# Two attention blocks on eight cores: a third of the keys' work, a value projection and the shifts' projections take other places in the order of the work

## The chip, the cores and the metric

The kernel runs on all 8 cores of one Trainium2 chip. Each core takes 2 of the 16 batches and exchanges nothing with the others. The metric is the device time in microseconds (us) of one launch, by its slowest core; the median of three runs stands for the kernel.

## The reference, cut to what matters

Two blocks follow each other. Only the second one's attention is touched here.

```
# block 0: x1 = x + gate * routed(layernorm(x), attention of x to the context, anchor)    (56 rows a batch)
# block 1, for each batch, 16 heads of 8 columns, 56 queries, 1500 context rows:
h    = (ctx - mean(ctx)) / sqrt(var(ctx) + eps)           # by context row
xkv  = (1 + scale) * h + bias
k, v = split(xkv @ Wkv + bkv)                             # 1500 x 128 each
q    = ada_ln(x1) @ Wq + bq
out  = softmax(q k^T / sqrt(8)) v                         # by head
y    = x1 + out @ Wp + bp
```

## The kernel before, in words

Each engine (TensorE, VectorE, ScalarE, GpSimd, and SyncE, which issues the transfers) has one instruction list in its own order. The lists are written out by hand in `program` and are tied together by semaphores; a waiting instruction holds back all that stand behind it on its engine.

**Keys.** The 1500 context rows of a batch are cut into three chunks of 500 columns; `keys(b, c)` projects chunk c of batch b into a bank of PSUM (L472). VectorE multiplies it by the rows' inverse deviations, which frees the bank (`scale_keys`, L1089). Then each chunk is split into three bf16 parts whose sum is the float32 key. For batch 1 ScalarE makes the first part (`first_part`, L807), adds the shift (`whole`, L817) and later rounds the remainder to the second part (`second_part`, L812); GpSimd subtracts in between (`rest`, L369, and `third_part`, L362). A core's SyncE then copies the parts into the stationary layout `kst` (`copy_keys`, L318), where the parts of a window of two heads lie below each other: for a half of the windows three copies of part 0, two of part 1 and one of part 2. For batch 1 the order is: half 0 parts 0 and 1 (5 copies), half 1 parts 0 and 1 (5), half 0 part 2, half 1 part 2. Each part's copies wait for that part of all three chunks.

**Maxima.** For each window and chunk (48 in all, 24 a batch) TensorE multiplies a block of queries by 500 keys (`maxima`, L655) into one of three banks, and VectorE takes the maximum along the row (L1181). Six of these make a set of two windows. The negated maximum of a set (L1188) is split into two bf16 numbers, for set 0 on VectorE (L1194, L1196), for all later ones on GpSimd (`split_maxima`, L389, L391). TensorE transposes them (`spread_maxima`, L666) and ScalarE writes them as two more rows of the query block (`copy_maxima`, L776), so that the scores come out already shifted.

**Scores and values.** There are 48 units of 4 score products each (`scores`, L690), with ScalarE's exponential on each (L922). Units 0 to 5 use set 0, units 6 to 11 set 1, and so on; the set for unit n is spread at unit n - 2. Before unit 0 the first 8 maxima are issued (`FIRST`), after that one or two go ahead of each unit: maximum 24, the first of batch 1, goes ahead of the scores of unit 14. It waits for the six copies of batch 1's half 0 (`k_copied1_0`). Units are multiplied by the values in steps (`values`, L712); a group of 12 units ends with its sums (`sums`, L723), a reciprocal and a product on VectorE, and the output projection (`project`, L733). `value_projection(b, c)` (L480) makes the values of a chunk.

`BESIDE` lists at which unit the sums, projections and spreads go; `TURNS` and `APART` say which PSUM bank each of them and the keys' chunks use.

Of the kernel before, what the change touches and what calls it, by code (L numbers as in the profile page):

```python
# [27 lines left out]
NC = S // CH  # L28
# [33 lines left out]
FIRST = 2 * NC + 2  # L62
# [2 lines left out]
FREE_BANKS = UNITS - 8  # L65
VALUES_AFTER = (9, 13, 16)
VALUES_LAST = (9, 11, 12, 13)
SUM_AFTER, Y_AFTER, COPY_AT = 7, 12, 5
VALUES_COPY = range(6, 6 + TPC)
TAIL = 14  # L70
HV = NF * H + E
# [2 lines left out]
def columns(*parts):  # L74

    at, n = {}, 0
    for name, width in parts:
# [18 lines left out]
BESIDE = sorted([(7, 1, "yc", 0)]  # L96
                + [(SETS[k][3] - LEAD, 4, "m", k) for k in range(1, len(SETS))]
                + [(KT * g + KT + after, stage, name, g) for g in range(GROUPS)
                   for after, stage, name in ((SUM_AFTER, 2, "sum"), (Y_AFTER, 5, "y"))])


TURNS = (["Wqk", "bT"] + [f"cT{b}_{c}" for c in range(NC) for b in range(B)] + ["rT0", "ss", "kvc", "wc0"]
         + ["k0_0", "rT1", "k0_1", "k0_2", "wc1", "k1_0", "k1_1", "v1_0", "v1_1", "m0"]
         + ["yc" if name == "yc" else f"{name}{k}" for _, _, name, k in BESIDE])
APART = {"k1_2": 2, "v0_0": 5, "v0_1": 6, "v0_2": 3, "v1_2": 3}


def beside(n):
# [38 lines left out]
def program(nc, a, out):  # L147
    with ExitStack() as ctx:
# [186 lines left out]
        @block.gpsimd  # L335
        def _(pool):
            g = nc.gpsimd
            g.memset(q0T[:, :, :], 0.0).then_inc(sem("q0T_clear"), 1)
            pool.wait_ge(sem("q0T_clear"), 1)
            for h in range(2):  # L340
                g.memset(mask[h][0:SLOTS, :], float(h)).then_inc(sem("mask_filled"), 1)
            pool.wait_ge(sem("mask_filled"), 2)
            for h in range(2):
                g.memset(mask[h][0:SLOTS // 2, :], 1.0 - h).then_inc(sem("mask_ready"), 1)
            g.memset(qblk[:, :, :, :].bitcast(F32), 0.0).then_inc(sem("qblk_clear"), 1)
            g.memset(sel[:, :, :, :].bitcast(F32), 0.0).then_inc(sem("sel_clear"), 1)
            g.memset(selS[:, :, :], 0.0).then_inc(sem("selS_clear"), 1)
            pool.wait_ge(sem("e0_ready"), 1)
            for b in range(B):
                g.memset(kst[b][:, :, S:SW], 0.0).then_inc(sem("kst_padded"), 1)  # L350
                g.memset(v1[b][:, :, :, VS - 1:VS], 1.0).then_inc(sem("v1_set"), 1)
                g.memset(vs[b][:, KT * NW * VS:KT * NW * VS + VW - VS], 0.0).then_inc(sem("v1_set"), 1)
            pool.wait_ge(sem("loaded_A"), 16)
            pool.wait_ge(sem("sel_clear"), 1)
            for slot, part in enumerate(Q_PART):
                g.tensor_copy(sel[:, part, :, slot:SLOTS:len(Q_PART)], ident.rearrange("p (w r) -> p w r", w=NW)).then_inc(sem("sel_ready"), 1)

            def third_part(b, c):
                at = slice(c * CH, (c + 1) * CH)
                pool.wait_ge(*rest_of(b, c))  # L360
                pool.wait_ge(sem(f"kpart{b}_1"), c + 1)
                g.tensor_tensor(kpc[b][:, 2, at], kr[b][:, at], kpc[b][:, 1, at], ALU.subtract).then_inc(sem(f"kpart{b}_2"), 1)  # L362

            def rest(b, c):

                at = slice(c * CH, (c + 1) * CH)
                pool.wait_ge(sem(f"k{b}_whole"), c + 1)
                pool.wait_ge(sem(f"kpart{b}_0"), c + 1)
                g.tensor_tensor(kr[b][:, at], kr[b][:, at], kpc[b][:, 0, at], ALU.subtract).then_inc(rest_of(b, c)[0], 1)  # L369

            pool.wait_ge(sem("loaded_G"), 16)
            pool.wait_ge(sem("selS_clear"), 1)
            for h, lo, hi in ((0, 0, DH), (0, 2 * DH, VW), (1, DH, 2 * DH)):
                g.tensor_copy(selS[:, h, :].rearrange("k (w x) -> k w x", x=VW)[:, :, lo:hi],
                              pg[:, G_AT["sums"]].unsqueeze(2).broadcast_to((128, HW, hi - lo))).then_inc(sem("selS_ready"), 1)
            rest(1, 0)
            rest(1, 1)
            third_part(1, 0)
            rest(1, 2)
            pool.wait_ge(sem("nm_ready"), 1)  # L380
            third_part(1, 1)
            third_part(1, 2)

            def split_maxima(k):

                g, lo, windows, _ = SETS[k]
                at = slice(NW * (g // 2) + lo, NW * (g // 2) + lo + windows)
                pool.wait_ge(sem("nm_found"), k)
                nc.gpsimd.tensor_copy(nm_parts[:, at, 0], nm[:, at]).then_inc(sem("nm_first"), 1)  # L389
                pool.wait_ge(sem("nm_first"), k)  # L390
                nc.gpsimd.tensor_tensor(nm_parts[:, at, 1], nm[:, at], nm_parts[:, at, 0], ALU.subtract).then_inc(sem("nm_ready"), 1)  # L391

            for k in range(1, 4):
                split_maxima(k)
            pool.wait_ge(sem("x1_ready"), 1)
            pool.wait_ge(*been_read("yc"))
            for b in range(B):
                at = slice(b * T, b * T + T)
                g.tensor_scalar(xres[:, at], x1T[:, at], yc[:, b:b + 1], None, ALU.add).then_inc(sem("xres_ready"), 1)
            for k in range(4, len(SETS)):  # L400
                split_maxima(k)
# [3 lines left out]
        def _(pe):  # L405
# [223 lines left out]
                if w % 2:  # L629
                    last.then_inc(sem("qs_ready"), 1)  # L630
            keys(1, 1)
            keys(1, 2)


            def maxima(n):

                if n >= MAXIMA:
                    return
                w, c = divmod(n, NC)
                b, w = divmod(w, NW)  # L640
                if c == 0 and b == 0 and w % 2 == 0:
                    pe.wait_ge(sem(f"qblk_ready{w // 2}"), 1)
                if c == 0 and w % HW == 0:
                    pe.wait_ge(sem(f"k_copied{b}_{w // HW}"), 16 * len(K_PART))
                if maxima_bank(n) == 6:
                    pe.wait_ge(sem("qblk_ready1"), 1)
                if n == 0:
                    pe.wait_ge(sem("ones_loaded"), 16 * B)
                    pe.wait_ge(sem("kst_padded"), B)
                if n == 2:  # L650
                    pe.wait_ge(*been_read("k1_2"))
                before = [k for k in range(n) if maxima_bank(k) == maxima_bank(n)]
                if before:
                    pe.wait_ge(sem("a_free"), before[-1] + 1)
                mm(bank[maxima_bank(n)][:, 0:CH], qblk[:, b, w, :], kst[b][:, w, c * CH:(c + 1) * CH],  # L655
                   start=True, stop=True).then_inc(sem("a_full"), 1)
# [20 lines left out]
            def scores(n):  # L677
# [6 lines left out]
                    pe.wait_ge(sem("exp_done"), before[-1] + 1)  # L684
                elif n >= 2:
                    pe.wait_ge(sem("a_free"), MAXIMA)
                if n < 2:
                    pe.wait_ge(sem(f"qblk_ready{2 + n}"), 1)
                for t, w, j in products:
                    last = mm(score_bank(n)[:, j * W2:(j + 1) * W2], kst[b][:, w, t * KP:t * KP + KW], qblk[:, b, w, 0:W2],  # L690
                              start=True, stop=True)
# [50 lines left out]

            for k in range(FIRST):
                if k == FIRST - 1:
                    pe.wait_ge(*been_read("v0_2"))
                    value_projection(1, 2)
                    idle(1)
                    spread_maxima(0)
                maxima(k)
                if k == 1:  # L750
                    value_projection(1, 0)
                    value_projection(1, 1)
                    pe.wait_ge(sem("qblk_ready3"), 1)
                if 2 < k < FIRST - 1:
                    idle(1)
            stages = {"yc": lambda _: shift_projection(),
                      "m": spread_maxima, "sum": sums, "y": project}
            for n in range(UNITS + TAIL):
                for k in maxima_at(n):
                    maxima(k)  # L760
                if n < UNITS:
                    scores(n)
                for k in values_at(n):
                    values(k)
                for name, k in beside(n):
                    stages[name](k)


        @block.scalar
        def _(act):  # L770
# [112 lines left out]
            for half in range(2):  # L883
                n = 2 * half
# [15 lines left out]
            first_part(1, 1)  # L900
            whole(1, 1)
            second_part(1, 0)
            first_part(1, 2)
            whole(1, 2)
            copy_values(1, 0)
            copy_values(1, 1)
            second_part(1, 1)
            copy_maxima(0)
            second_part(1, 2)

            def copy_acc(g):
                act.wait_ge(sem("pv_done"), step_of(KT * g + KT - 1) + 1)
# [4 lines left out]
            for n in range(UNITS + TAIL):  # L917
                if n < UNITS:
                    act.wait_ge(sem("b_full"), n + 1)
                    if n >= NPROB:  # L920
                        act.wait_ge(sem("pv_done"), step_of(n - NPROB) + 1)
                    run(prob[n % NPROB], score_bank(n)[0:KP, 0:HW * W2], ACT.Exp).then_inc(sem("exp_done"), 1)  # L922
                if n in VALUES_COPY:
                    copy_values(1, 2, [n - VALUES_COPY[0]])
                for name, k in beside(n):
# [8 lines left out]
        def _(dve):  # L934
# [238 lines left out]
                last.then_inc(sem(f"qblk_ready{n}"), 1)  # L1173

            scale_keys(1, 1)
            scale_keys(1, 2)

            def reduce_scores(n):
                if n < MAXIMA:
# [3 lines left out]
            def set_maxima(k):  # L1183
# [2 lines left out]
                at = slice(NW * (g // 2) + lo, NW * (g // 2) + lo + windows)  # L1186
                dve.wait_ge(sem("a_free"), NC * at.stop)
                highest = v.tensor_reduce(nm[:, at], mx[:, at, :], AX.X, ALU.max, negate=True)  # L1188
                if k:
                    highest.then_inc(sem("nm_found"), 1)  # L1190
                    return
                chain(highest)
# [32 lines left out]

            for n in range(FIRST):
                pass_maxima(n)

            def value_shift():
                u = "yc"  # L1230
# [69 lines left out]
```

## Time and profile before

| | us |
|---|---|
| median of three runs | 98.31 |
| lowest, highest | 98.18, 107.31 |
| the profiled execution's own time | 98.45 |
| span of its slowest core (core 0) | 96.6 |
| TensorE busy in that span | 87.9 |
| VectorE busy | 67.5 |
| ScalarE busy | 58.0 |
| GpSimd busy | 16.7 |

The span is from the first to the last instruction of core 0; the remaining 1.85 us of the profiled time lie around it. All times of rows count from the start of the span of their own core. Busy shares are means over stages with different limits, so the change is read in its own stage, from the queries' blocks (about 44 us) to the first scores of batch 1 (about 64 us).

### The profile page before, as it was taken

To read this page: it belongs to the slowest core of one execution; us is meant where nothing else is said; L and a number is where in the kernel's file an instruction comes from. 1 tells how busy PE (TensorE), PEld (TensorE's weight loads), DVE (VectorE), ACT (ScalarE), POOL (GpSimd) and SP (SyncE) were. 2 spreads that over 40 slices of the span, in tenths; PEclk is the share of its full clock that TensorE was granted. 3 is DMA by queue.
4 is the path that set the end of the run, shared out by engine and by line. 5 is a ranking of instruction groups with operands and counts; after the bars stand their busy time and mean duration, and the time that the engine had idled before them with its cause. 6 is when DMAs were issued, how large, how long until landed. Compare 5 with 4: busy or idle time off the path is not lost.

```text
span 96.6 us, 2649 instructions; the slowest of 8 cores (94.5 to 96.6 us)
## 1 busy us (share of the span) xinstructions
PE 87.9 (91%) x1001; PEld 62.3 (65%) x1001; DVE 67.5 (70%) x204; ACT 58.0 (60%) x143; POOL 16.7 (17%) x49
## 2 busy tenths in 40 slices
PE   5978989999999998999998999999999999889940
PEld 1646436898978875977844457567766776668740
DVE  1456794879471898998979999977998799403030
ACT  5226442644005656769999899867675777577310
POOL 7400000000075200000595711040101010100000
PEclk9999999985999999999999999999999999999998
DMA  1989981089871275679929289800000000000000
GB/s 46 171 233 281 289 297 51 6 208 198 226 267 28 43 286 147 148 186 222 204 70 217 80 210 215 231 10 0 7 0 0 7 0 0 18 1 3 7 0 12
DMA packets 4697, 11.17 MB, mean 116 GB/s; under 512 B 1065, under 2 KB 1321, under 8 KB 4684
## 3 DMA queue, kind: packets, MB, share of 16 engines
q1 hardware_dynamic: 4684, 10.99, 44.1%
q8 instruction: 8, 0.13, 0.5%
q14 instruction: 5, 0.04, 0.1%
HBM read 6.31 MB, written 0.07 MB: 66 GB/s over the span
## 4 chain that ended last, share of the span: by engine, by line
PE 70%; DMA 8%; SPq 6%; DVE 5%; ACT 5%; issue 4%; POOL 0%; DVEq 0%; ACTq 0%
PE bank L712 11%; PE bank L655 9%; PE bank L690 9%; DMA pd<-D 8%; SPq L273 6%; PE bank L472 6%; PE bank L480 5%; PE bank L457 3%; DVE mx L1181 3%; PE bank L723 2%; PE bank L450 2%; PE bank L733 2%; PE bank L511 2%; PE bank L437 2%; PE bank L583 2%
## 5 line engine op out<-in xcount | busy, mean ns | idle before, releaser
L1181 DVE TENSOR_REDUCE mx<-bank 112x1 f32<-112x500 f32 x48 | 29.7, 671 | 3.5 <-PE bank L655 3.4
L690 PE MATMUL bank<-qblk,kst 98*128 98x112 bf16 x192 | 16.8, 213 | 1.2 <-ACT P0T L922 0.4
L655 PE MATMUL bank<-kst,qblk 98*128 98x500 bf16 x48 | 17.5, 378 | 0.3 <-DVE mx L1181 0.2
L690 PEld LDWEIGHTS bank<-qblk,kst 98*128 98x128 bf16 x192 | 12.4, 98 | 8.2 <-ACT qblk L776 2.3
L922 ACT ACTIVATE ctxT<-bank 125x448 f32<-125x448 f32 x18 | 9.0, 545 | 2.8 <-PE bank L690 2.6
L437 PE MATMUL bank<-warm 128*128 128x512 bf16 x22 | 7.9, 451 | 1.2 <-DVE warm L996 1.2
L712 PE MATMUL bank<-ctxT,vs 125*32 125x112 f32 x144 | 8.6, 262 | 0.0
L825 ACT ACTIVATE vs<-bank,rstd 125x128 f32<-125x128 f32 x24 | 7.0, 377 | 1.3 <-PE bank L480 1.3
L655 PEld LDWEIGHTS bank<-kst,qblk 98*128 98x128 bf16 x48 | 4.8, 102 | 4.3 <-issue 2.3
L922 ACT ACTIVATE pd<-bank 125x448 f32<-125x448 f32 x12 | 6.2, 545 | 2.0 <-PE bank L690 1.9
L712 PEld LDWEIGHTS bank<-ctxT,vs 125*32 125x32 f32 x144 | 6.5, 109 | 0.4
L776 ACT ACTIVATE ctxT<-bank 128x500 f32<-128x500 f32 x6 | 3.5, 588 | 4.9 <-PE bank L431 4.8
L480 PEld LDWEIGHTS bank<-wsc,ctxT 128*125 128x125 f32 x48 | 5.8, 188 | 0.7 <-issue 0.5
L472 PE MATMUL bank<-ctxT,wsc 128*128 128x500 f32 x12 | 6.1, 600 | 0.0
L922 ACT ACTIVATE P0T<-bank 125x448 f32<-125x448 f32 x9 | 4.7, 543 | 2.1 <-PE bank L690 2.1
L1203 DVE RECIPROCAL rsum<-bank 128x56 f32<-128x56 f32 x4 | 2.0, 504 | 5.6 <-PE bank L723 5.6
L480 PE MATMUL bank<-wsc,ctxT 128*125 128x128 f32 x48 | 5.9, 273 | 0.0
L369 POOL TENSOR_TENSOR kr<-kr,kpc 128x500 f32<-128x500 f32 x3 | 3.4, 1138 | 14.0 <-ACT kr L817 13.9
L712 PE MATMUL bank<-pd,vs 125*32 125x112 f32 x96 | 5.8, 262 | 0.0
L389 POOL CAST nm_parts<-nm 112x2 bf16<-112x2 f32 x7 | 1.3, 187 | 24.7 <-DVE nm L1188 24.7
L968 DVE BATCH_NORM_STATS2 st<-ctxn 125x6 f32<-125x128 f32 x24 | 5.0, 278 | 0.4 <-DMA ctxn<-ctx 0.4
L807 ACT ACTIVATE kpc<-kr,kc 128x500 bf16<-128x500 f32 x6 | 4.3, 709 | 0.9 <-DVE kr L1089 0.9
(207 smaller groups left out, 177.1 us busy)
## 6 DMA issues: line engine op xcount, KB each, us to landing
kst<-kpc SPq DMA_DIRECT2D x24, 187.5 KB, 3.3
rB<-r_scr SPq DMA_DIRECT2D x2, 750.0 KB, 6.0
ctxn<-ctx SPq DMA_DIRECT2D x6, 224.0 KB
pd<-D SPq DMA_DIRECT2D x1, 513.5 KB, 4.3
pe<-E SPq DMA_DIRECT2D x1, 512.0 KB, 8.2
pd<-D SPq DMA_DIRECT2D x1, 449.5 KB, 7.5
pf<-F SPq DMA_DIRECT2D x1, 449.5 KB, 8.8
pc<-C SPq DMA_DIRECT2D x1, 448.0 KB, 8.2
```

The lines of the kernel that those rows point to most:

```text
L273: sp.dma_start(dst, src).then_inc(sem(f"loaded_{name}"), 16)
L437: mm(bank[7][:, 0:512], warm[:, 0:128], warm[:, :], start=True, stop=True)
L472: fill(u, mm(turn_bank(u)[:, 0:CH], wsc[:, b, 0:H], ctxT[b][:, c * CH:(c + 1) * CH], start=True, stop=True))
L480: last = mm(turn_bank(u)[0:KP, j * H:(j + 1) * H], ctxT[b][:, t * KP:(t + 1) * KP], wsc[:, b, H:2 * H], start=True, stop=True)
L655: mm(bank[maxima_bank(n)][:, 0:CH], qblk[:, b, w, :], kst[b][:, w, c * CH:(c + 1) * CH], start=True, stop=True).then_inc(sem("a_full"), 1)
L690: last = mm(score_bank(n)[:, j * W2:(j + 1) * W2], kst[b][:, w, t * KP:t * KP + KW], qblk[:, b, w, 0:W2], start=True, stop=True)
L712: last = mm(accO[g % 2][at:at + VW, 0:W2], vs[b][:, (t * NW + w) * VS:(t * NW + w) * VS + VW], prob[n % NPROB][:, j * W2:(j + 1) * W2], st ...
L807: run(kpc[b][:, 0, at], kr[b][:, at], ACT.Identity, bias=kc[:, b:b + 1]).then_inc(sem(f"kpart{b}_0"), 1)
L825: last = run(v1[b][:, t, :, 0:16], turn_bank(u)[0:KP, j * H:(j + 1) * H].rearrange("p (w x) -> p w x", w=NW), ACT.Copy, scale=rstd[b][:, t ...
L922: run(prob[n % NPROB], score_bank(n)[0:KP, 0:HW * W2], ACT.Exp).then_inc(sem("exp_done"), 1)
L968: chain(v.bn_stats(st[b][:, t, :], ctxn[b][0:KP, t, :]))
L1181: v.tensor_reduce(mx[:, n // NC, n % NC:n % NC + 1], bank[maxima_bank(n)][0:W2, 0:CH], AX.X, ALU.max).then_inc(sem("a_free"), 1)
```

## The change

The third chunk of batch 1's keys is taken out of the stretch ahead of the maxima on all engines. On TensorE `keys(1, 2)` goes behind maximum 2, into bank 4 and not bank 2, and the value projections (1, 0), (1, 1) and (1, 2) go behind maximum 2, behind maximum 3 and behind the scores of unit 1. On VectorE its scaling goes behind maximum 5 and set 0. On ScalarE its first part goes behind the copy of set 0's shifts, `whole` behind exponential 0 and the second part behind exponential 3. On GpSimd its remainder goes behind the third part of chunk 1. The split of set 1 moves from GpSimd to VectorE. In the units' loop the shifts are spread ahead of the values of the same unit, and the sums and projection of group 2 stand at units 44 and 46, not 43 and 48.

```diff
-SUM_AFTER, Y_AFTER, COPY_AT = 7, 12, 5
+SUM_AFTER, Y_AFTER, COPY_AT = (7, 7, 8, 7), (12, 12, 10, 12), 5
+SECOND_AT = 3
-APART = {"k1_2": 2, "v0_0": 5, "v0_1": 6, "v0_2": 3, "v1_2": 3}
+APART = {"k1_2": 4, "v0_0": 5, "v0_1": 6, "v0_2": 3, "v1_2": 3}
 # GpSimd
             third_part(1, 0)
-            rest(1, 2)
             pool.wait_ge(sem("nm_ready"), 1)
             third_part(1, 1)
+            rest(1, 2)
             third_part(1, 2)
...
-            for k in range(1, 4):
+            for k in range(2, 4):
                 split_maxima(k)
 # TensorE
             keys(1, 1)
-            keys(1, 2)
...
-                if n == 2:
-                    pe.wait_ge(*been_read("k1_2"))
...
-                if n < 2:
-                    pe.wait_ge(sem(f"qblk_ready{2 + n}"), 1)
+                if n == 0:
+                    pe.wait_ge(*been_read("k1_2"))
+                if n == 1:
+                    pe.wait_ge(sem("qblk_ready3"), 1)
...
             for k in range(FIRST):
                 if k == FIRST - 1:
-                    pe.wait_ge(*been_read("v0_2"))
-                    value_projection(1, 2)
-                    idle(1)
                     spread_maxima(0)
                 maxima(k)
-                if k == 1:
+                if k == 2:
+                    pe.wait_ge(sem("qblk_ready2"), 1)
+                    keys(1, 2)
                     value_projection(1, 0)
+                if k == 3:
                     value_projection(1, 1)
                     pe.wait_ge(sem("qblk_ready3"), 1)
-                if 2 < k < FIRST - 1:
+                if 3 < k < FIRST - 1:
                     idle(1)
...
                 if n < UNITS:
                     scores(n)
+                if n == 1:
+                    pe.wait_ge(*been_read("v0_2"))
+                    value_projection(1, 2)
+                for name, k in beside(n):
+                    if name == "m":
+                        spread_maxima(k)
                 for k in values_at(n):
                     values(k)
                 for name, k in beside(n):
-                    stages[name](k)
+                    if name in stages:
+                        stages[name](k)
 # ScalarE
             second_part(1, 0)
-            first_part(1, 2)
-            whole(1, 2)
             copy_values(1, 0)
             copy_values(1, 1)
             second_part(1, 1)
             copy_maxima(0)
-            second_part(1, 2)
+            first_part(1, 2)
...
                     run(prob[n % NPROB], score_bank(n)[0:KP, 0:HW * W2], ACT.Exp).then_inc(sem("exp_done"), 1)
+                if n == 0:
+                    whole(1, 2)
+                if n == SECOND_AT:
+                    second_part(1, 2)
 # VectorE
             scale_keys(1, 1)
-            scale_keys(1, 2)
...
-                if k:
+                if k > 1:
                     highest.then_inc(sem("nm_found"), 1)
                     return
...
             for n in range(FIRST):
                 pass_maxima(n)
+                if n == 2 * NC - 1:
+                    scale_keys(1, 2)
```

## Rows read from the trace of the kernel before

**Rows 1.** Spans and mean granted TensorE clock of two cores.
```profile
core 0: 96.6 us, clock 0.980
core 2: 95.0 us, clock 0.998
```

**Rows 2.** Busy time by stretch, core 0: PE, PEld, DVE, ACT, POOL; clock; DMA share; GB/s.
```profile
50.00:60.00 10.00, 9.29 (x101) 5.76 (x102) 9.74 (x22) 9.27 (x25) 4.48 (x8) 1.00 0.69 170
60.00:70.00 10.00, 9.87 (x178) 6.53 (x171) 8.59 (x19) 7.36 (x17) 1.57 (x6) 1.00 0.26 67
```

**Rows 3.** VectorE in order of time, core 0: start, us, instructions, idle before them.
```profile
45.60 1.49 DVE L1089 TENSOR_TENSOR kr<-bank,rB 128x500 f32<-128x500 f32 x2
47.01 1.25 DVE L1181 TENSOR_REDUCE mx<-bank 112x1 f32<-112x500 f32 x2
48.80 2.44 DVE L1181 TENSOR_REDUCE mx<-bank 112x1 f32<-112x500 f32 x4 [0.54 <-PE bank L655]
51.67 0.17 DVE L1196 TENSOR_TENSOR nm_parts<-nm,nm_parts 112x2 bf16<-112x2 f32 x1
51.75 3.78 DVE L1181 TENSOR_REDUCE mx<-bank 112x1 f32<-112x500 f32 x6
55.64 3.60 DVE L1181 TENSOR_REDUCE mx<-bank 112x1 f32<-112x500 f32 x6
```

**Rows 4.** The chain that ended last: TensorE's keys, value projections and one maximum.
```profile
44.64 1.74 PE bank L472 x4
46.80 1.75 PE bank L480 x16
49.19 0.21 PE bank L655
```

**Rows 5.** ScalarE in order of time, core 0.
```profile
48.66 0.70 ACT L807 ACTIVATE kpc<-kr,kc 128x500 bf16<-128x500 f32 x1
49.87 2.15 ACT L825 ACTIVATE vs<-bank,rstd 125x128 f32<-125x128 f32 x8
52.92 0.62 ACT L812 ACTIVATE kpc<-kr 128x500 bf16<-128x500 f32 x1
53.56 1.55 ACT L922 ACTIVATE pd<-bank 125x448 f32<-125x448 f32 x3
55.69 0.54 ACT L922 ACTIVATE pd<-bank 125x448 f32<-125x448 f32 x1 [0.58 <-PE bank L690]
```

**Rows 6.** Key copies issued by SyncE, core 0, in two windows: first issue, length, count.
```profile
53.56 1.18 SPq L318 DMA_DIRECT2D kst<-kpc  x2
58.84 1.81 SPq L318 DMA_DIRECT2D kst<-kpc  x2
```

**Rows 7.** Batch 1's last second part on core 1, by ScalarE.
```profile
52.01 0.62 ACT L812 ACTIVATE kpc<-kr 128x500 bf16<-128x500 f32 x1
```

**Rows 8.** The 11th key copy of batch 1 on core 1, issued at 58.5 us.
```profile
DMA to landing us min/median/max: 4.2/4.2/4.2
```

**Rows 9.** TensorE's weight load for maximum 24, on core 1 and on core 0.
```profile
62.70 0.10 PEld L655 LDWEIGHTS bank<-kst,qblk 98*128 98x128 bf16 x1 [0.23 <-DMA kst<-kpc]
63.56 0.10 PEld L655 LDWEIGHTS bank<-kst,qblk 98*128 98x128 bf16 x1 [0.17 <-issue]
```

**Rows 10.** Busy time from 60 to 63 us, core 0, columns as in Rows 2.
```profile
60.00:63.00 3.00, 2.91 (x50) 1.60 (x46) 2.99 (x7) 2.63 (x7) 0.00 (x0) 1.00 0.85 215
```

**Rows 11.** Copy of part 2 for batch 0's half 0, issued at 41.5 us, core 0.
```profile
DMA to landing us min/median/max: 2.7/2.7/2.7
```

**Rows 12.** Waits of core 0 from 84 to 88 us: us in total, times, longest.
```profile
PE bank L723 <- ACT pf L915: 0.2, 1, 0.2
PEld bank L690 <- ACT qblk L776: 0.3, 1, 0.3
```

**Rows 13.** One stretch on core 0 and on core 2, columns as in Rows 2.
```profile
21.00:22.00 1.00, 1.00 (x5) 0.82 (x4) 0.80 (x3) 0.00 (x0) 0.00 (x0) 0.50 1.56 393
21.00:22.00 1.00, 1.00 (x13) 0.89 (x13) 0.96 (x6) 0.81 (x2) 0.00 (x0) 1.00 0.37 90
```

More of the change, by code:

```diff
@@ L98 @@
                 + [(KT * g + KT + after, stage, name, g) for g in range(GROUPS)
-                   for after, stage, name in ((SUM_AFTER, 2, "sum"), (Y_AFTER, 5, "y"))])
+                   for after, stage, name in ((SUM_AFTER[g], 2, "sum"), (Y_AFTER[g], 5, "y"))])
 TURNS = (["Wqk", "bT"] + [f"cT{b}_{c}" for c in range(NC) for b in range(B)] + ["rT0", "ss", "kvc", "wc0"]
@@ L387, in split_maxima @@
                 at = slice(NW * (g // 2) + lo, NW * (g // 2) + lo + windows)
-                pool.wait_ge(sem("nm_found"), k)
+                pool.wait_ge(sem("nm_found"), k - 1)
                 nc.gpsimd.tensor_copy(nm_parts[:, at, 0], nm[:, at]).then_inc(sem("nm_first"), 1)
-                pool.wait_ge(sem("nm_first"), k)
+                pool.wait_ge(sem("nm_first"), k - 1)
                 nc.gpsimd.tensor_tensor(nm_parts[:, at, 1], nm[:, at], nm_parts[:, at, 0], ALU.subtract).then_inc(sem("nm_ready"), 1)
-            for k in range(1, 4):
+            for k in range(2, 4):
                 split_maxima(k)
@@ L744, in _ @@
                 if k == FIRST - 1:
-                    pe.wait_ge(*been_read("v0_2"))
-                    value_projection(1, 2)
-                    idle(1)
                     spread_maxima(0)
                 maxima(k)
-                if k == 1:
+                if k == 2:
+                    pe.wait_ge(sem("qblk_ready2"), 1)
+                    keys(1, 2)
                     value_projection(1, 0)
+                if k == 3:
                     value_projection(1, 1)
                     pe.wait_ge(sem("qblk_ready3"), 1)
-                if 2 < k < FIRST - 1:
+                if 3 < k < FIRST - 1:
                     idle(1)
             stages = {"yc": lambda _: shift_projection(),
-                      "m": spread_maxima, "sum": sums, "y": project}
+                      "sum": sums, "y": project}
             for n in range(UNITS + TAIL):
```

## The prediction

> **What bounds the kernel now.** First the spans by core: core 0 is the slowest with 96.6 us [rows 1]. Then the busy time by stretch: from 50 to 60 us VectorE is busy for 9.74 us of 10, from 60 to 70 us TensorE for 9.87 and VectorE for 8.59 [rows 2]. So VectorE's maxima set the pace first and TensorE's list afterwards. VectorE in order of time shows its run: two key scalings from 45.60, two maxima, 0.54 us of waiting for TensorE, and from 48.80 to past 59 us one maximum every 0.61 us without a gap [rows 3].
>
> Behind these engines runs a third line that the busy shares hide: batch 1's keys must be in `kst` before maximum 24, the first product of batch 1. ScalarE finishes their last second part at 52.92 + 0.62 = 53.54 [rows 5], and SyncE issues the fourth copy at 53.56, in the same moment [rows 6]. Seven copies (two of half 0, all five of half 1) stand between that moment and the eleventh, half 0's part 2, issued at 58.84 [rows 6]; with 4.2 us to landing [rows 8] it is there at 63.0. TensorE's load for maximum 24 starts at 63.56 on core 0 [rows 9]: half a microsecond of slack. On core 1 the slack is nothing: the same copy, issued at 58.5, lands at 62.7, and the load at 62.70 had waited 0.23 us for just that transfer [rows 8, 9]. Whatever delays the last second part by more than 0.5 us delays TensorE from unit 14 on.
>
> **The change part by part.**
>
> *Head of the stretch.* TensorE's two key chunks take 1.74 us, so one is 0.87; four tiles of values are 0.87 too (1.75 for eight) and a maximum 0.21 [rows 4]. Without `keys(1, 2)` maxima 0 to 2 leave TensorE by 44.64 + 0.87 + 0.63 = 46.15. VectorE scales one chunk at 45.60 and starts its maxima at 46.2 in place of 47.01 [rows 3]. But maximum 3 now stands behind `keys(1, 2)` and one value projection: 46.15 + 1.74 = 47.9, and VectorE starts on it 0.25 us later (before, the values ended at 48.55 and VectorE started at 48.80 [rows 3, 4]), so at 48.15. Maximum 4 stands behind the other projection: 47.9 + 0.21 + 0.87 = 48.98, VectorE at 49.23, maximum 5 at 49.84 to 50.5. Before, that end was 48.80 + 2.44 = 51.24 [rows 3]. So set 0 and its split are ready some 0.75 us earlier, at 51.1 in place of 51.84.
>
> *VectorE after set 0.* It now pays the third scaling, 0.61 us: maximum 6 starts at 50.5 + 0.51 + 0.6 = 51.6, against 51.75 [rows 3]: 0.15 us is left of the lead. Then the split of set 1 comes onto VectorE. Set 0 with its split held the next maximum back by 51.75 - 51.24 = 0.51, set 1 without it by 55.64 - 55.53 = 0.11 [rows 3]; so +0.4. From maximum 12 on VectorE is 0.25 us later than before. The units up to 9 follow VectorE, and so TensorE would come to maximum 24 at 63.8 in place of 63.56. What the first scores gain in time is lost there, before it reaches the end. GpSimd is relieved of one split, which ended nothing else.
>
> *Value projection (1, 2)*, 0.87 us, stands behind the scores of unit 1, where TensorE waits for VectorE anyway: nothing. ScalarE's first part and `whole` (0.70 us each [rows 5]) now stand around exponential 0; they hold it back, but units 2 and 3 wait for maxima that VectorE hasn't reached: nothing on the units, and ScalarE's idle 0.58 us before exponential 3 [rows 5] covers part of it.
>
> *The second part.* This is the costly one. It stands behind exponential 3. That one started at 55.69 because TensorE was waiting for VectorE [rows 5]; with VectorE 0.15 us early it starts at 55.54. The second part then runs from 56.05 to 56.67: 3.1 us later than 53.54. GpSimd's third part behind it ends long before the turn of its copies, the last two of twelve. On SyncE the three copies of half 0's part 0 go out early, as they need only the first part; the other nine are queued behind the second part. From that moment to half 0's last landing core 0 took 63.04 - 53.54 = 9.5 us and core 1 took 62.70 - 52.63 = 10.07 [rows 5 to 9]. Neither the copies nor their order changes, and the transfers load the 16 engines to 0.85 from 60 to 63 us [rows 10], so I take core 0's own 9.5: landing at 56.67 + 9.5 = 66.2, high end 66.75 by core 1. For a low end: issues 0.59 us apart (1.18 for two [rows 6]) and the 2.7 us that batch 0's part 2 needed when little else was under way [rows 11] give 56.67 + 7 x 0.59 + 2.7 = 63.5, hence no wait at all. I take the high region, since core 0 and core 1 show the very same queue. TensorE loads maximum 24 at 66.2 in place of 63.56: **+2.6 us** (range 0 to +3.2). Behind that load stands all of TensorE's list, scores 14 to 47 and the values, and TensorE was full from there on, so nothing gives it back.
>
> [...]
>
> *Shifts ahead of values, sums at 44.* At units 16 and 28 TensorE has no gap, so the earlier spread buys nothing. Near the end it waits 0.3 us for the shifts' copy and 0.2 us for the accumulators' copy [rows 12]; both go, less what moves elsewhere: **-0.4 us** (-0.5 to 0).
>
> **Sum.** The span of core 0: 96.6 + 2.6 - 0.4 = 98.8; the profiled execution 98.45 + 2.2 = 100.65, which is 2.4% above the median of 98.31 (the profiled run stands 0.14 above that median). I say 100.6 us. Under 2% either way (96.35 to 100.28) is about what a measurement of this kernel can't tell from no change.
>
> **The rivals.**
>
> *A. The copies land in time* (chance 0.20). The 3 copies that go first leave the queue emptier, issues come at their shortest, and the wait is 0 to 1 us. For it: the low end above, and the DMA engines weren't full just after 53.5 us. Against: two cores took 9.5 and 10.07 us. Time: 98.45 - 0.4 + 0 to 1 = 98.0 to 99.1. That is the other side: not slower. It decides where the landing comes before 64.5, that is, within 7.8 us of the second part's end.
>
> *B. The head's lead carries to the end, and the time falls* (0.08). Set 0 is 0.75 us earlier; if VectorE didn't pay it back and the copies were in time, 98.45 - 0.75 - 0.4 = 97.3, at best 96.5. Against: VectorE is busy for 9.74 of 10 us [rows 2] and receives 0.4 us of work.
>
> *C. The wait also costs the clock* (0.10). On core 0 the granted clock stood at 0.50, the 1.2 GHz level, in a stretch where core 2 kept 1.00 [rows 13], though TensorE was busy on both; core 2's span is 1.6 us shorter [rows 1]. If 2.6 us of idle TensorE made it fall once more: 100.6 + 1.6 = 102.2. The Trainium skill (TensorE: Matmul & The Clock Gate, HAM oscillation) warns that a matmul engine that waits for transfers is slowed again afterwards. Core 0's row shows a fall without such a wait, so the rule isn't needed for it and stays a rival.
>
> *D. The second part falls even later* (0.05), if ScalarE reaches exponential 3 late through the inserted work: each 0.5 us is 0.5 us of the end, 101.2 to 101.8.
>
> **How the numbers follow.** The forecast with a wait of 1.4 to 3.2 us has 0.57: 99.5 to 101.3. With A, C, B and D the range 98.0 to 101.8 leaves out C and B, just under 0.2. Slower by over 2% needs a wait over 2.2 us: two thirds of the forecast (0.38), C and D: 0.52. Faster by over 2% is a tail of B: 0.03. Within: 0.45.
>
> **What would show it.** ScalarE's last L812 should end near 56.7 and SyncE's fourth copy start with it. TensorE's load for maximum 24 should wait for a transfer `kst<-kpc`, 2 us or more, on all cores; VectorE and ScalarE fall idle with it. Set 0's split should end near 51.1 and maximum 12 on VectorE start near 55.9, without the GpSimd split of set 1. If the load waits for nothing, the queue's term was wrong; if it waits 2.5 us and the span doesn't grow, TensorE wasn't the bound behind unit 14.

## The result and the profile after

The changed kernel takes 104.63 us (five runs, 104.1 to 104.85); the kernel before, timed beside it, 98.74. The ratio is 1.061, 95% interval 1.056 to 1.066: slower by 6%. The forecast was 100.6 us in a range of 98.0 to 101.8. The direction was right, the size was not: the time lies outside the range, and the added time is 6 us where 2.3 were forecast. In some executions of any of these kernels the cores of one die show a lower clock and end later; the ratios leave such executions out, and the traces of experiments 3, 8, 10 and 12 are of such ones.

The spans and clocks by core come first again. The spread between cores has grown from 2.1 to 5.0 us, and the clocks, which were 0.98 to 1.00, have fallen; one core has kept the most.

```profile
core 0: 99.9 us, clock 0.965
core 1: 102.1 us, clock 0.967
core 2: 99.3 us, clock 0.957
core 3: 101.6 us, clock 0.953
core 4: 97.8 us, clock 0.984
...
core 7: 102.8 us, clock 0.935
```

Core 4 shows the forecast mechanism without a fall of the clock in this stretch, core 7 (the slowest) everything else on top. I set both against core 0 of before, always from the start of VectorE's scaling of chunk 1 (45.60 us there [rows 3]), because cores start this stretch at different times.

ScalarE on core 4, in order of time: exponentials 2 and 3, then the moved second part; and SyncE's fourth copy (answering [rows 5] and [rows 6]).

```profile
53.74 1.16 ACT L927 ACTIVATE pd<-bank 125x448 f32<-125x448 f32 x2 [0.80 <-PE bank L690]
54.80 0.61 ACT L819 ACTIVATE kpc<-kr 128x500 bf16<-128x500 f32 x1
...
55.44 0.55 SPq L319 DMA_DIRECT2D kst<-kpc  x1
```

TensorE's loads for maximum 24 on core 4 and on core 7, each with the wait before it (answering [rows 9]):

```profile
64.67 0.10 PEld L653 LDWEIGHTS bank<-kst,qblk 98*128 98x128 bf16 x1 [2.18 <-DMA kst<-kpc]
...
67.83 0.10 PEld L653 LDWEIGHTS bank<-kst,qblk 98*128 98x128 bf16 x1 [4.24 <-DMA kst<-kpc]
```

The second part ends at 55.41, the copies start with it, and the load waits 2.18 us for a transfer. On core 4 the queue does what it did before, only later (9.26 us from the second part's end to the load, 10.02 before with the slack in it), and core 7 waits almost twice as long as core 4.

VectorE on core 4, which answers [rows 3]:

```profile
44.40 0.66 DVE L1098 TENSOR_TENSOR kr<-bank,rB 128x500 f32<-128x500 f32 x1
44.98 2.63 DVE L1189 TENSOR_REDUCE mx<-bank 112x1 f32<-112x500 f32 x4
48.02 1.26 DVE L1189 TENSOR_REDUCE mx<-bank 112x1 f32<-112x500 f32 x2 [0.41 <-PE bank L653]
...
49.72 0.16 DVE L1204 TENSOR_TENSOR nm_parts<-nm,nm_parts 112x2 bf16<-112x2 f32 x1
```

Set 0 is split 49.88 - 44.40 = 5.48 us after the scaling; before it was 51.84 - 45.60 = 6.24.

Then the clock. Busy time by stretch on core 7 (columns as in [rows 2]):

```profile
48.00:50.00 2.00, 1.13 (x7) 0.30 (x5) 1.90 (x7) 1.90 (x7) 0.89 (x2) 1.00 0.00 0
...
52.00:54.00 2.00, 2.00 (x11) 1.67 (x11) 0.96 (x2) 0.49 (x2) 1.13 (x1) 0.50 0.87 211
...
64.00:66.00 2.00, 0.00 (x0) 0.00 (x0) 0.00 (x0) 0.00 (x0) 0.90 (x3) 0.88 0.69 179
...
68.00:70.00 2.00, 2.00 (x14) 1.24 (x12) 1.36 (x2) 0.91 (x2) 0.00 (x0) 0.50 0.00 0
70.00:72.00 2.00, 2.00 (x39) 1.59 (x36) 0.68 (x1) 1.08 (x3) 0.00 (x0) 0.50 0.00 0
```

The seventh column is the granted clock. It stands at 0.50, the 1.2 GHz level, in two places (besides the last microseconds of the span, where every core of every trace falls to it): from 52 us, after a stretch in which TensorE was busy for only 1.13 of 2 us, and from 66 to 72 us, in and behind the wait. Core 4 had the same shares ahead of 52 us (1.13 of 2 us, then 1.60, on both cores) and kept its clock, so the idle time makes a fall possible and doesn't settle it:

```profile
48.00:50.00 2.00, 1.13 (x7) 0.36 (x5) 1.87 (x6) 2.00 (x8) 1.18 (x2) 1.00 0.02 5
```

At 0.50 a float32 matmul of the value projection takes longer; the two rows are L481 on core 7 at 45 to 47 us and at 51.7 to 53.5 us:

```profile
L481 PE MATMUL bank<-wsc,ctxT x15: 270/272/273, 45.2 to 46.9; 128*125 128x128 f32 x15
...
L481 PE MATMUL bank<-wsc,ctxT x8: 421/421/433, 51.7 to 53.3; 128*125 128x128 f32 x8
```

Core 4, between 62 and 70 us, waited too and kept its clock:

```profile
62.00:64.00 2.00, 0.74 (x32) 0.49 (x23) 0.44 (x2) 0.41 (x1) 1.19 (x4) 1.00 0.90 238
64.00:66.00 2.00, 1.30 (x13) 0.76 (x14) 0.90 (x2) 0.70 (x2) 0.00 (x0) 1.00 0.04 8
66.00:68.00 2.00, 2.00 (x49) 1.51 (x48) 1.37 (x3) 1.39 (x4) 0.00 (x0) 1.00 0.00 0
```

So the path from VectorE's scaling to the end of the span splits into three pieces (us), read from these rows and those of before:

| piece | before, core 0 | after, core 4 | after, core 7 |
|---|---|---|---|
| scaling of chunk 1 to end of the last second part | 7.94 | 11.01 | 12.68 |
| from there to the load for maximum 24 | 10.02 | 9.26 | 11.20 |
| from that load to the end of the span | 33.04 | 33.13 | 34.97 |
| sum | 51.0 | 53.4 | 58.85 |

Core 4's sum is 2.4 us more than before, where the forecast said 2.2. Core 7 pays 5.45 us more than core 4: 1.67 in the head, 1.94 in the transfers, 1.84 behind the wait. Of the 7.85 us by which core 7's sum exceeds that of core 0 before, the span shows 6.2 (102.8 against 96.6), since core 7 began this stretch 1.65 us earlier, at 43.95 and not 45.60. The metric goes by the slowest core, and on four of the eight (1, 3, 5, 7) the wait was 3.8 to 4.4 us against 2.0 to 2.2 on the others; behind it seven of eight show 0.50.

### The profile page after: what moved, and what is told of

It is laid out like the page before. It is cut to its first block, busy times and chain, and to the rows that moved or that the text cites. A ratio compares the mean times of both kernels' runs of the same rounds, so it can differ in the third digit from the quotient of the medians.

```text
span 102.8 us, 2645 instructions; the slowest of 8 cores (97.8 to 102.8 us)
## 1 busy us (share of the span) xinstructions
PE 88.9 (87%) x999; PEld 63.0 (61%) x999; DVE 68.1 (66%) x206; ACT 58.0 (56%) x143; POOL 16.4 (16%) x47
## 4 chain that ended last, share of the span: by engine, by line
PE 61%; DMA 13%; SPq 10%; DVE 5%; ACT 5%; issue 3%; DVEq 0%; ACTq 0%
PE bank L712 9%; PE bank L653 8%; PE bank L690 8%; DMA pd<-D 7%; DMA kst<-kpc 6%; SPq L274 6%; PE bank L481 6%; PE bank L473 5%; SPq L319 4%; PE bank L458 3%; DVE mx L1189 2%; PE bank L733 2%; PE bank L723 2%; PE bank L512 2%; PE bank L451 2%
## 5 line engine op out<-in xcount | busy, mean ns | idle before, releaser
L653 PE MATMUL bank<-kst,qblk 98*128 98x500 bf16 x48 | 19.0, 410 | 4.5 <-DMA kst<-kpc 4.0
L690 PEld LDWEIGHTS bank<-qblk,kst 98*128 98x128 bf16 x192 | 13.4, 103 | 9.5 <-ACT qblk L783 2.3
L690 PE MATMUL bank<-qblk,kst 98*128 98x112 bf16 x192 | 17.8, 221 | 1.2 <-ACT P0T L927 0.4
L712 PE MATMUL bank<-ctxT,vs 125*32 125x112 f32 x144 | 9.3, 276 | 0.0
L438 PE MATMUL bank<-warm 128*128 128x512 bf16 x20 | 7.2, 463 | 1.2 <-DVE warm L1005 1.2
L712 PEld LDWEIGHTS bank<-ctxT,vs 125*32 125x32 f32 x144 | 7.2, 116 | 0.3
L481 PEld LDWEIGHTS bank<-wsc,ctxT 128*125 128x125 f32 x48 | 6.6, 208 | 1.0 <-issue 0.9
L481 PE MATMUL bank<-wsc,ctxT 128*125 128x128 f32 x48 | 7.0, 298 | 0.0
L712 PE MATMUL bank<-P0T,vs 125*32 125x112 f32 x72 | 5.4, 291 | 0.1
```

The source lines that it names most:

```text
L438: mm(bank[7][:, 0:512], warm[:, 0:128], warm[:, :], start=True, stop=True)
L481: last = mm(turn_bank(u)[0:KP, j * H:(j + 1) * H], ctxT[b][:, t * KP:(t + 1) * KP], wsc[:, b, H:2 * H], start=True, stop=True)
L712: last = mm(accO[g % 2][at:at + VW, 0:W2], vs[b][:, (t * NW + w) * VS:(t * NW + w) * VS + VW], prob[n % NPROB][:, j * W2:(j + 1) * W2], st ...
```

## The experiments

Ratios are to the kernel before, timed on the same chip in the same rounds. My theory after the first reading: the late second part holds back the copies, TensorE waits for them, and its idle stretches let its clock fall, on a core here and there ahead of the spread of set 0 and on most cores behind the wait. The rival: the longer head and VectorE's added work cost the time, and the wait only shows it.

**Experiment 1, the second part two exponentials earlier.**

```diff
-SECOND_AT = 3
+SECOND_AT = 1
```

> The changed kernel with the second part of batch 1's last chunk behind exponential 1 in place of 3. Theory (the copies decide): the second part ends some 1.0 to 1.4 us earlier than in the changed kernel, so TensorE's wait at maximum 24 shrinks by as much (from 2.0 to about 0.8 us on half of the cores, from 4.2 to about 3 us on the others) and the time falls by 1 to 3 us, to 101.5 to 103.5, as some cores keep their clock. Rival (the longer head and VectorE's extra split cost the time): no difference, 104.5.

Measured: ratio 1.016 (1.000 to 1.032), from three executions of 100.5 to 101.8 us. On core 3, which kept its clock in the head, the second part ends 9.95 us after the scaling and not 11.01, and the load waits 0.7 us and not 2 to 4. The time fell by more than I had said, and with the short waits no core's clock fell behind maximum 24 until the last microseconds of the span. It fell in the head, between 50 and 58 us, on five of eight, though, and on a sixth at 59 us. The edit has a price of its own: VectorE's maximum 12 starts 10.58 us after its maximum 0 on that core, and 9.76 in the changed kernel. The position of one 0.6 us instruction decides some 4% of the time (3 to 6 by the interval).

**Experiment 2, half 0's copies first.** The second part stays late; only SyncE's order changes.

```diff
             for half in range(2):
-                for part in range(2):
+                for part in range(3):
                     copy_keys(1, half, part)
-            for half in range(2):
-                copy_keys(1, half, 2)
```

> The changed kernel with SyncE's copies of batch 1 in the order half 0 parts 0, 1, 2, then half 1 parts 0, 1, 2; nothing else is changed. Theory: half 0 is complete about 4.5 us after the second part's end and not 9.1 to 11.3, so maximum 24 waits for nothing, no core's clock falls there, and the time comes back to 98 to 99.5, all but at the time of before. Rival (the wait is only where time shows that is lost elsewhere, in the head, by the first clock fall or in VectorE's added work): above 101 even without the wait.

Measured: ratio 1.009 (1.004 to 1.014). TensorE's load for maximum 24 on core 0 had only the usual gap before it, and the clock behind it stayed at 1.00 on every core until the last microseconds of the span:

```profile
65.04 0.10 PEld L651 LDWEIGHTS bank<-kst,qblk 98*128 98x128 bf16 x1 [0.17 <-issue]
```

That is 18.3 us after the scaling, where before it was 17.96: the head's own cost is 0.3 us. So five of the six per cent hang on the copies' order together with the late second part, the clock that fell behind the wait included, and the rival falls for this part. What is left for it is about 0.9%. One core (6) showed 0.50 in the head and was 1.5 us later at maximum 24 for it:

```profile
50.00:52.00 2.00, 1.16 (x9) 0.51 (x9) 1.90 (x7) 1.87 (x5) 0.92 (x1) 1.00 0.00 0
...
54.00:56.00 2.00, 2.00 (x11) 1.47 (x11) 0.67 (x2) 0.11 (x1) 0.48 (x1) 0.50 0.92 214
```

**Experiment 3, the wait filled with matmuls on zeros.**

```diff
             for n in range(UNITS + TAIL):
+                if n == 14:
+                    for _ in range(18):
+                        mm(bank[1][:, 0:512], warm[:, 0:128], warm[:, :], start=True, stop=True)
```

> The changed kernel with 18 matmuls of 512 columns on zeros (some 3.9 us) on TensorE ahead of maximum 24, so that it is busy while the copies come. Theory (the wait also costs the clock): the wait's end stays where it is, but the granted clock stays at 1.00 behind it and the stretch from the load of maximum 24 to the end takes 33.1 us and not 34.3 to 35.6; time 102.3 to 103.2, 1.5 to 2.3 us below the changed kernel. Rival (the clock falls for another reason than idle TensorE, or all cores fall together): clock 0.50 behind the fill as well, 104.5 or more.

Measured: ratio 1.044 (1.028 to 1.059). In the traced execution cores 2 and 4 came late to this stretch, so I read the clock only from the load for maximum 24 on: to the end it takes 33.0 to 33.1 us on all eight cores, where the changed kernel had 33.1 on one core and 34.3 to 35.6 on seven. On core 1 the clock is 1.00 through the fill and behind it:

```profile
64.00:68.00 4.00, 4.00 (x21) 1.82 (x20) 0.00 (x0) 0.00 (x0) 0.97 (x3) 1.00 0.30 93
68.00:72.00 4.00, 3.97 (x68) 2.73 (x67) 3.23 (x6) 3.06 (x8) 0.00 (x0) 1.00 0.00 0
```

TensorE was busy with nothing of use, and the stretch behind it became 1.2 to 2.5 us shorter on seven cores: idle TensorE was what cost the clock. The ratio came out 1 to 2% below that of the changed kernel, but the two intervals overlap, so the gain in time is likely and not shown. The matmuls on zeros also lasted too long for half of the cores: the load came 10.8 to 10.9 us after the second part's end on every core, where cores 0, 2, 4 and 6 had needed 9.1 to 9.3. I had expected the end of the wait to stay where it was. That a TensorE which waits for transfers is slowed again afterwards is the rule of the Trainium skill (TensorE: Matmul & The Clock Gate, HAM oscillation), which the forecast had left among the rivals. The traces agree for seven of eight cores; core 4 waited 2.18 us and kept its clock, core 6 waited 1.97 us and lost it.

**Experiment 4, the units' loop alone.** The kernel before with the shifts ahead of the values, and sums and projection of group 2 at units 44 and 46.

```diff
-SUM_AFTER, Y_AFTER, COPY_AT = 7, 12, 5
+SUM_AFTER, Y_AFTER, COPY_AT = (7, 7, 8, 7), (12, 12, 10, 12), 5
...
+                for name, k in beside(n):
+                    if name == "m":
+                        spread_maxima(k)
                 for k in values_at(n):
                     values(k)
...
```

> The kernel before with only the two changes in the units' loop: shifts spread ahead of the same unit's values, sums and projection of group 2 at units 44 and 46. By the prediction's term: 0.4 us less than before (98.0). By the one core of the changed kernel that kept its clock (33.1 us from maximum 24 to the end, as before): no difference, within 0.2 us.

Measured: ratio 0.988 (0.981 to 0.996), and in the trace 30.47 us from the load for maximum 24 to VectorE's last instruction on core 2, where before it was 94.45 - 63.56 = 30.89 (core 0). On core 2 the clock fell during the last output projection; on the seven others it was 30.40, and so 0.49 us less. The term of -0.4 us is confirmed. My second expectation, drawn from core 4's equal 33.1 us, was wrong: there the last output projection took 0.91 us and not 0.65, at a clock that had fallen again near the end, and the end step after the store took 0.3 us more (see experiment 7), which together hid the gain.

**Experiment 5, the gap in the head filled** (on top of experiment 2).

```diff
                 if k == FIRST - 1:
+                    idle(4)
                     spread_maxima(0)
```

> The changed kernel with half 0's copies first and, new, four matmuls on zeros (0.88 us) ahead of the spread of set 0, where TensorE sat idle for 0.87 us. Theory (that gap lets the clock fall in the head on some cores of some executions): no core shows 0.50 between 50 and 58 us, the first maximum to the load of maximum 24 takes 17.7 us on every core, and the time is 0.5 to 1% below the kernel without this fill (whose ratio to the kernel before was 1.009). Rival (the fall in the head comes from somewhere else): falls as often as without the fill, ratio unchanged.

Measured: ratio 1.003 (0.999 to 1.007), no core at 0.50 in the head. From the first maximum to the load of maximum 24 seven cores took 17.7 us as expected; core 0 took 18.1 without a fall of its clock. The gap in the changed kernel (core 7) and the fill (core 2), as TensorE's rows; the second counts the four new matmuls and one of before:

```profile
49.49 0.26 PE L664 MATMUL bank<-identB,nm_parts 112*2 112x112 bf16 x2 [0.87 <-DVE nm_parts L1204]
```
```profile
48.02 1.24 PE L436 MATMUL bank<-warm 128*128 128x512 bf16 x5
49.27 0.26 PE L662 MATMUL bank<-identB,nm_parts 112*2 112x112 bf16 x2
```

**Experiment 6, the units' loop and half 0's copies first**, on the head of before (the edits of experiments 4 and 2).

> The kernel before with the two changes in the units' loop and with half 0's copies first, and none of the head's changes. Theory: the waits of 0.2 to 0.4 us at maximum 24 go, span 0.1 to 0.3 us below that of the kernel with the loop's changes alone (ratio 0.988), so 0.984 to 0.988. Rival (no slack is needed there, since the wait runs beside a wait for VectorE): ratio unchanged, 0.988.

Measured: ratio 0.992 (0.988 to 0.996), so the expected gain over experiment 4 did not show. The waits of 0.2 to 0.4 us for the copies are gone on all cores.

**Experiment 7, the split of set 1 back on GpSimd** (on top of experiment 5).

```diff
             third_part(1, 1)
             rest(1, 2)
+            split_maxima(1)
             third_part(1, 2)
...
-                if k > 1:
+                if k:
                     highest.then_inc(sem("nm_found"), 1)
```

> The kernel with half 0's copies first and the head filled, and with the split of set 1 back on GpSimd, between its remainder and third part of chunk 2. Theory (the split holds VectorE 0.4 us): maximum 12 on VectorE starts 0.4 us sooner against the first maximum, maximum 24 is loaded 0.2 to 0.4 us sooner, ratio 0.3% lower than without this edit. Rival (GpSimd's later answer delays the spread of set 1 and TensorE loses it again): maximum 24 no sooner.

Measured: ratio 1.000 (0.995 to 1.005). VectorE's maximum 12 starts 9.36 us after its maximum 0 and not 9.76: the 0.4 us that the rows of before gave for the split. But maximum 24 is loaded only 0.11 us sooner (17.57 against 17.68 us after maximum 0), less than expected. Exponential 4, which stands behind the second part, points to why: in the kernel before (core 0) it starts 56.20 - 45.60 = 10.60 us after the scaling, in the changed kernel (core 4) 55.31 - 44.40 = 10.91, and here (core 2) 54.50 - 43.57 = 10.93, though VectorE is earlier.

```profile
56.20 0.54 ACT L922 ACTIVATE P0T<-bank 125x448 f32<-125x448 f32 x1
```
```profile
55.31 0.54 ACT L927 ACTIVATE P0T<-bank 125x448 f32<-125x448 f32 x1
```
```profile
54.50 0.54 ACT L927 ACTIVATE P0T<-bank 125x448 f32<-125x448 f32 x1
```

From there to exponential 9 ScalarE's instructions follow each other without a gap in all three. So it seems to be the second part on ScalarE that holds the units there; no run moves it alone while the copies come in time.

The split's place also goes with the end of the program. Behind the last store SyncE waits for TensorE's sequencer, 0.5 us in experiment 5 and 0.2 us here (core 2 of each):

```profile
SPq L149 <- PEq L149: 0.5, 1, 0.5
```
```profile
SPq L149 <- PEq L149: 0.2, 1, 0.2
```

The stretch from the load of maximum 24 to the end of the span is 0.33 us shorter for it on every core (32.52 to 32.56 us against 32.84 to 32.88), and the two experiments differ in nothing but the split. Both gains together are 0.44 us in the trace, 0.4%. The difference between the two ratios is within their intervals.

**Experiment 8, the changed kernel again, on the chip of experiments 5 to 7.**

> The changed kernel once more, on this chip. By the theory (copies, then clock) it is slower by 4.5 to 6.5%, every core waits 1.9 to 4.5 us at maximum 24 and most show 0.50 behind it. If the longer waits (4 us, on cores 1, 3, 5 and 7) belong to the odd cores, they show there again; if they are chance in the transfers' tail, other cores have them or none.

Measured: ratio 1.056 (1.049 to 1.064). In the trace every core waited, 2.1 to 2.6 us; the waits of 4 us of cores 1, 3, 5 and 7 did not come back. So they don't belong to the odd cores as such. Five of the eight cores showed 0.50 behind the wait. What stretched the long transfers stays open: in the first trace of the changed kernel the eleventh copy took 6.3 us to land on core 1 and 6.4 on core 7, on core 4 it took 4.6, with the same queue ahead of it; here it took 4.3 to 4.8 on all eight. The ratio rests on other executions than the traced one, so it is likely, and not shown, that the kernel is 6% slower without the long waits as well.

**Experiments 9 to 12, four of these again on one chip**, since experiments 2 and 5, and 4 and 6, had run on different ones. They are experiments 2, 5, 4 and 6 in this order.

> The changed kernel with half 0's copies first, again, on one chip with the next three. Theory: ratio 1.005 to 1.010; one core in eight or more shows 0.50 between 50 and 58 us.

> The same with four matmuls ahead of the spread of set 0, again. Theory (the idle gap lets the clock fall): ratio 0.4 to 0.8% below the kernel without the fill on this same chip, no core at 0.50 between 50 and 58 us. Rival (the earlier difference was that of two chips): the same ratio as without the fill.

> The kernel before with the units' loop of the changed one, again. Theory: 0.4 us less than before, ratio 0.995 to 0.997; the earlier 0.988 held chance. A rival would be that the loop is worth 1%: 0.988 to 0.991.

> The kernel before with the units' loop of the changed one and half 0's copies first, again. Theory: 0.1 to 0.3 us below the kernel with the loop alone, ratio 0.992 to 0.995. Rival: the copies' order is worth nothing, ratio as with the loop alone.

| | ratio | 95% interval |
|---|---|---|
| 9: half 0 first | 1.006 | 1.002 to 1.009 |
| 10: and the head filled | 0.996 | 0.992 to 1.001 |
| 11: units' loop alone | 0.995 | 0.990 to 0.999 |
| 12: and half 0 first | 0.997 | 0.993 to 1.002 |

Four matmuls on zeros are worth 0.9% (9 against 10), a little over what was expected. In 9 one core (3) had its clock at 0.50 in the head and came to maximum 24 1.9 us late. Over the other traces: with the changed head and no fill (the changed kernel, experiments 1, 2 and 9) 9 of 32 cores fell there (between 50 and 58 us), with the fill (5 and 7) none of 16, with the old head (before, 4, 6 and 11) none of 32. The copies' order is worth nothing that can be measured on the old head (11 against 12), where 0.1 to 0.3 us were expected; its waits vanish in the trace, and they are a tenth of a microsecond or two.

**The version to keep** is the kernel before with the units' loop of the change (experiments 4 and 11): 0.988 and 0.995 of the time before, both intervals below 1, and so below the changed kernel by some 6%. Against the kernel before, the gain is about 1% or less.

## Why the prediction was right or wrong

The steps that failed are three, and together they are the 5.45 us of core 7 over core 4: the value projection costed at nothing in the head (1.67 us by the clock), the high end of the queue's term (1.94 us), and the clock behind the wait, kept as rival C and left out of the range (1.84 us).

*The queue behind the second part: right.* The second part was forecast 3.1 us later against the scaling and came 3.07 later where the clock held (11.01 against 7.94). The wait was forecast for all cores and came on all. From the second part's end to the landing I took 9.5 us; cores 0, 2, 4 and 6 took 9.1 to 9.3. Experiments 1 and 2 show from both sides (the source earlier, the queue shorter) that this is the cause of the wait.

*The high end of that term: wrong.* I set it at +3.2 us by core 1 of before (10.07 us). Cores 1, 3, 5 and 7 took 10.9 to 11.4. Two cores of one execution were too few to bound the slowest of eight.

*The head: right in its sum, in part by luck, and wrong for the clock.* Set 0 was 0.76 us earlier (5.48 against 6.24), and the load without a wait would have stood 0.31 us later than before (experiment 2) where I had 0.25. I had put this down to VectorE and the split of set 1. Experiment 7 takes the split away, VectorE's maximum 12 is then earlier than before (9.95 us after the scaling against 10.04), and maximum 24 is still 0.2 us late. By the rows that comes from ScalarE, where the second part stands ahead of exponential 4 and that starts 0.31 us later, a term I had not costed. Worse, the step that put `value_projection(1, 2)` "behind the scores of unit 1 ... nothing" was wrong. In the old head that projection and a matmul on zeros kept TensorE busy until set 0 was there; moved away, they leave 0.87 us of idle time that ends no chain. I costed the work at nothing and didn't ask what it had covered. Where the clock fell behind it, as on core 7, it cost 1.67 us. Experiments 9 and 10 show this with the gap open and filled: ratio 1.006 and 0.996.

*Rival C, the clock behind the wait: the wrong side of the odds.* It had the right mechanism and a fair price (1.6 us; measured 1.2 to 2.5), but a chance of 0.10, and the range stopped below it. The argument against it was that [rows 13] show a fall without a wait. The trace bears that out as far as it goes: in the 6 us ahead of that row TensorE was busy for 5.82 us on core 0, whose clock then fell, and for as much on core 2, whose clock did not.

```profile
15.00:21.00 6.00, 5.82 (x45) 4.73 (x45) 4.01 (x17) 2.85 (x10) 0.00 (x0) 0.99 0.21 45
15.00:21.00 6.00, 5.82 (x44) 4.79 (x44) 4.56 (x20) 2.97 (x10) 0.00 (x0) 1.00 0.38 103
```

But that says that a fall can come otherwise, not that a wait is harmless. Besides, a chance per core is not the chance for the time. Seven of eight cores fell in one execution, and the slowest of eight counts.

*Rival A, copies in time, and B, the lead carried through:* neither came. D's later second part came on cores 0 and 7 alone, by 1.6 to 1.7 us, and by the clock, not by the inserted work. B's premise can be seen in experiment 10, where copies and clock are both mended: 0.996, not a gain of 1 to 2%.

*The units' loop: right in itself*, -0.42 to -0.49 us in the trace of experiment 4 for a term of -0.4. In the changed kernel most of it was lost at the end of the program, where the moved split goes with 0.33 us that the forecast had no term for.

*The sum.* On core 4 it was right within 0.2 us (2.4 against 2.2), in part by luck: the load came 2.3 us late and not 2.6, and from there to the end the core took 0.1 us more and not 0.4 less. The rest of the error lies in the 5.45 us by which the slowest core exceeded core 4: two clock falls and a longer tail of the transfers. (The chances for slower by over 2% add up to 0.53, where the prediction has 0.52.)

## What to carry to other kernels

When a wait is moved onto TensorE's path, or filler work off it, price the idle time twice: once as time, and once as the clock behind it on the slowest core. When a producer is moved later, count the transfers queued behind it to the one the consumer needs; here the delay of 3 us brought no wait once that one was issued first. A term read from two cores of one execution has no high end for eight.

## What the runs showed of the hardware

- Behind a stretch in which TensorE sat idle for 0.87 us before one spread, the granted clock fell to 0.50 on 9 of 32 cores; filled with matmuls on zeros, on none of 16. Cores 4 and 7 of the changed kernel had the same busy shares there, and only core 7's clock fell. Behind a wait of 2 to 4 us it fell on 7 of 8 cores, behind waits of up to 0.7 us (experiment 1) on none, and with the wait filled on none.
- At 0.50 the same float32 matmul of 128 columns took 421 ns and not 272.
- Of the twelve copies within a core the first took 2.5 us from issue to landing and the eleventh 4.6 us (core 4); on core 1 the eleventh took 6.3 us, unexplained.
- Behind the last store SyncE waited 0.5 us for TensorE's sequencer in experiments 1, 2 and 5, and 0.2 us in the kernel before and in experiments 4, 6 and 7. The span is 0.3 us longer for it. It goes with the split of set 1 on VectorE (experiment 5 against 7); what in it sets the wait stays open.
